# A new order of one step in a six-layer attention part: reciprocals ahead of the norms, projections among scores and exponentials

### What is the reference?

```python
DEPTH, HEADS, DIM_HEAD, WINDOW, QK_SCALE = 6, 16, 64, 32, 8.0

def attn_layer(x, Wqkv, qs, ksc, Wo):
    q, k, v = split(x @ Wqkv)                 # 16 heads of 64
    q = l2norm(q) * qs
    k = l2norm(k) * ksc
    q = q * cos * scale + rotate_half(q) * sin * scale
    k = k * cos * inv + rotate_half(k) * sin * inv
    out = local_attention(q, k, v)            # window of 32 looks at itself and the one before
    return out @ Wo

def local_attention(q, k, v):
    sim = jnp.einsum('bhwie,bhwje->bhwij', bq, bk2) * QK_SCALE
    sim = jnp.where(mask, -jnp.finfo(sim.dtype).max, sim)
    attn = jax.nn.softmax(sim, -1)
    return jnp.einsum('bhwij,bhwje->bhwie', attn, bv2)

def ffn_layer(x, g, bln, W1, b1, W2, b2):
    xn = (x - mu) / jnp.sqrt(var + 1e-05) * g + bln
    a, gate = jnp.split(xn @ W1 + b1, 2, -1)
    return a * jax.nn.gelu(gate, approximate=False) @ W2 + b2
```

### Which lines change?

TensorE, VectorE and ScalarE get a new order of the same instructions within a step. On VectorE the denominators' reciprocals come ahead of the norms of n + 1, the first rotary product comes ahead of the maxima, and the addition of the feed-forward bias is taken out of `feed_norm` and put behind the second gate. On TensorE the projection chunks move up among the transposes, scores and shifts, the four value chunks are spread over the second half, and the denominators come between the value matmuls, where each now waits for the exponentials. On ScalarE the squares stand among the evacuations, gelus and exponentials, and all eight numerators come after the last exponential. No arithmetic is added or taken away.

```diff
@@ project_v (TensorE)
                     if k == 0:
                         if not is_first(n):
-                            pe.wait_ge(p3_ready, ONE + 8 * n)
+                            pe.wait_ge(p3_ready, ONE + 8 * n - 4)
                         pe.wait_ge(wv_loaded, 16 * l + 16)
                         pe.wait_ge(xs_ready, ONE + n + 1)
+                    if k == 2 and not is_first(n):
+                        pe.wait_ge(p3_ready, ONE + 8 * n)
@@ denominators (TensorE)
+                if part == 0:
+                    pe.wait_ge(p3_ready, ONE + 8 * n + 8)
@@ step (TensorE)
-                turn(n, range(4))
+                turn(n, (0,))
                 if with_feed:
                     feed1(bb, n - 1)
-                if with_next:
-                    project_qk(la, n + 1, 0)
-                turn(n, range(4, 8))
+                project(0)
+                turn(n, range(1, 5))
+                project(1)
+                turn(n, range(5, 8))
                 maxima(n, 0)
-                if with_next:
-                    project_qk(la, n + 1, 1)
-                maxima(n, 1)
                 if with_feed:
                     feed2(n - 1)
+                maxima(n, 1)
+                hidden(0)
+                project(2)
+                hidden(1)
                 scores(n, 0)
-                if with_feed:
-                    feed3(lb, n - 1, 0)
-                    feed3(lb, n - 1, 1)
                 turn_maxima(n)
-                if with_next:
-                    project_qk(la, n + 1, 2)
-                if with_feed:
-                    feed3(lb, n - 1, 2)
+                hidden(2)
                 shifts(n, 0)
+                project(3)
                 scores(n, 1)
-                shifts(n, 1)
-                if with_next:
-                    project_qk(la, n + 1, 3)
-                    project_qk(la, n + 1, 4)
+                project(4)
                 if with_feed:
                     feed4(n - 1)
-                for i in range(8):
-                    if i == 1 and with_feed:
-                        pe.wait_ge(rf_done, n + 3)
+                shifts(n, 1)
+                project(5)
+                value_chunks(0)
+                project(6)
+                values(n, 0)
+                project(7)
+                if with_feed:
+                    pe.wait_ge(rf_done, n + 3)
+                values(n, 1)
+                value_chunks(1)
+                denominators(n, 0)
+                values(n, 2)
+                values(n, 3)
+                denominators(n, 1)
+                for i in range(4, 8):
                     values(n, i)
-                    if with_next and i in PROJECT_BESIDE:
-                        project_qk(la, n + 1, PROJECT_BESIDE[i])
-                for part in range(2):
-                    denominators(n, part)
-                if with_next:
-                    project_v(la, n + 1, range(2))
+                value_chunks(2)
                 spread_reciprocals(n, with_next)
-                if with_next:
-                    project_v(la, n + 1, range(2, 4))
+                value_chunks(3)
                 combine(l, n)
@@ step (VectorE); products(k) is multiply(n + 1, k)
+                products(0)
                 maxima(n, 0)
                 maxima(n, 1)
                 negate(n)
-                for k in range(8):
-                    if with_next:
-                        multiply(n + 1, k)
-                    if with_feed:
-                        if k in (1, 2, 3):
-                            feed_gate(n - 1, k - 1)
-                        if k == 4:
-                            feed_add(lb, bb, n - 1)
-                    if with_next and k == 4:
-                        squares(n + 1, 0)
+                if with_feed:
+                    feed_gate(n - 1, 0)
+                products(1)
+                if with_feed:
+                    feed_gate(n - 1, 1)
+                    feed_bias(bb)
+                    feed_gate(n - 1, 2)
+                products(2, 3, 4, 5)
+                if with_feed:
+                    feed_add(lb, bb, n - 1)
+                if with_next:
+                    squares(n + 1, 0)
+                products(6, 7)
                 if with_next:
                     squares(n + 1, 1)
+                reciprocals(n)
+                if with_next:
                     norms(n + 1)
-                reciprocals(n)
                 combine(b, n)
@@ step (ScalarE); squares(k) is square(n + 1, k), gelu(c) is feed_gelu(n - 1, c)
-                evacuate(n, range(4))
-                if with_next:
-                    square(n + 1, 0)
-                evacuate(n, range(4, 8))
-                if with_next:
-                    square(n + 1, 1)
+                evacuate(n, range(7))
+                squares(0)
+                evacuate(n, (7,))
                 if with_feed:
                     feed_in(n - 1)
-                    feed_gelu(n - 1, 0)
-                    feed_gelu(n - 1, 1)
+                squares(1)
+                gelu(0)
+                squares(2)
+                gelu(1)
                 shift_maxima(n)
-                if with_next:
-                    square(n + 1, 2)
-                if with_feed:
-                    feed_gelu(n - 1, 2)
+                gelu(2)
                 if is_first(n):
                     act.wait_ge(p3_zero, ONE + 1)
                 act.wait_ge(sp_done, ONE + 4 * n)
-                for m in range(4):
-                    probabilities(n, 0, m)
-                if with_next:
-                    square(n + 1, 3)
-                    square(n + 1, 4)
-                for i in range(4):
-                    probabilities(n, 1, i)
-                    numerators(n, i)
-                    if with_next and i in PROJECT_BESIDE:
-                        square(n + 1, PROJECT_BESIDE[i])
-                for i in range(4, 8):
+                probabilities(n, 0, 0)
+                squares(3)
+                probabilities(n, 0, 1)
+                squares(4)
+                probabilities(n, 0, 2)
+                probabilities(n, 0, 3)
+                squares(5)
+                probabilities(n, 1, 0)
+                probabilities(n, 1, 1)
+                squares(6)
+                probabilities(n, 1, 2)
+                probabilities(n, 1, 3)
+                squares(7)
+                for i in range(8):
                     numerators(n, i)
```

More of the change, by code:

```diff
@@ L642, in program @@
         spread_bank = [M[0], M[1], F, bank[1]]
-        PROJECT_BESIDE = {0: 5, 2: 6, 3: 7}
         score_tiles = [(E0, E1), (E2, F)]
@@ L858, in step, with project, value_chunks, hidden @@
                 with_feed, with_next = not is_first(n), not is_last(n)
+                def project(*chunks):
+                    if with_next:
+                        for k in chunks:
+                            project_qk(la, n + 1, k)
+                def value_chunks(*chunks):
+                    if with_next:
+                        project_v(la, n + 1, chunks)
+                def hidden(c):
+                    if with_feed:
+                        feed3(lb, n - 1, c)
                 if with_next:
@@ L994, in feed_norm, with feed_bias @@
                 dve.sem_inc(fn_ready, 1)
+            def feed_bias(b):
                 link(v.tensor_tensor(r[:, 2 * b:2 * b + 2, :], r[:, 2 * b:2 * b + 2, :],
@@ L1039, in step, with products @@
                     tables(la)
+                def products(*chunks):
+                    if with_next:
+                        for k in chunks:
+                            multiply(n + 1, k)
+                products(0)
                 maxima(n, 0)
@@ L1076, in last_dve @@
                 feed_gate(LAST, c)
+            feed_bias(3)
             feed_add(DEPTH - 1, 3, LAST)
@@ L1141, in step, with squares, gelu @@
                 with_feed, with_next = not is_first(n), not is_last(n)
+                def squares(*chunks):
+                    if with_next:
+                        for k in chunks:
+                            square(n + 1, k)
+                def gelu(c):
+                    if with_feed:
+                        feed_gelu(n - 1, c)
                 if with_next:
                     shift_x(n + 1)
-                evacuate(n, range(4))
-                if with_next:
-                    square(n + 1, 0)
-                evacuate(n, range(4, 8))
-                if with_next:
-                    square(n + 1, 1)
+                evacuate(n, range(7))
+                squares(0)
+                evacuate(n, (7,))
                 if with_feed:
                     feed_in(n - 1)
-                    feed_gelu(n - 1, 0)
-                    feed_gelu(n - 1, 1)
+                squares(1)
+                gelu(0)
+                squares(2)
+                gelu(1)
                 shift_maxima(n)
-                if with_next:
-                    square(n + 1, 2)
-                if with_feed:
-                    feed_gelu(n - 1, 2)
```

(1 more changed line is left out.)

### What did one profiled run look like?

One profiled execution on the slowest core, in us unless ns is written; L12 is line 12 of the kernel. 1 busy time (PEld: TensorE's weight loads), 2 busy tenths in 40 slices (PEclk: granted clock), 3 DMA queues, 4 the chain that ended last, 5 costly groups with the idle time before them and its releaser, 6 DMA issues.

```text
span 2727.5 us, 60696 instructions
## 1 busy us (share of the span) xinstructions
PE 2121.9 (78%) x25646; PEld 1279.0 (47%) x25646; DVE 1346.8 (49%) x3229; ACT 970.9 (36%) x1580; POOL 429.6 (16%) x134
## 2 busy tenths in 40 slices
PE   4969886998997875496777777877777787777776
PEld 1436533553333344132555555555555455555545
DVE  6551255334334442456555555555555555555553
ACT  0423332221221222042444444444544444454443
POOL 0000000000000002202323232222223222223230
PEclk9989867987997776598888888898988888988988
DMA  7001000000000002010000000000000000000000
GB/s 206 1 16 31 16 1 17 24 24 1 1 1 31 1 1 74 20 52 1 2 2 25 18 3 17 15 14 2 25 18 3 17 12 16 2 25 18 2 2 9
DMA packets 45061, 52.23 MB, mean 19 GB/s; under 512 B 5248, under 2 KB 38992, under 8 KB 43776
## 3 DMA queue, kind: packets, MB, share of 16 engines
q1 hardware_dynamic: 43776, 46.32, 5.6%
q0 software_dynamic: 1024, 2.10, 0.3%
HBM read 44.67 MB, written 3.74 MB: 18 GB/s over the span
## 4 chain that ended last, share of the span: by engine, by line
PE 60%; DVE 17%; ACT 12%; issue 8%; DMA 1%; POOL 1%; SPq 1%; DVEq 0%; ACTq 0%; POOLq 0%
ACT arena L1124 5%; PE single L681 4%; PE double L1618 4%; PE single L1408 4%; PE mixed L819 3%; PE double L711 3%; PE mixed L845 3%; PE double L1449 3%; PE double L728 3%; PE mixed L1476 2%; PE single L1404 2%; PE mixed L852 2%; DVE small L952 2%; DVE arena L947 2%; ACT arena L1094 2%
## 5 line engine op out<-in xcount | busy, mean ns | idle before, releaser
L1197 POOL TENSOR_TENSOR arena<-arena 128x2048 f32<-128x2048 f32 x48 | 217.6, 4534 | 915.2 <-DVE arena L943 915.2
L1833 DVE TENSOR_REDUCE mx<-single 128x2 f32<-128x512 f32 (+1 forms) x320 | 208.1, 664 | 181.1 <-PE single L1408 178.4
L2115 ACT ACTIVATE arena<-double 128x1024 f32<-128x1024 f32 (+1 forms) x160 | 148.5, 982 | 303.1 <-PE double L1457 303.1
L942 DVE TENSOR_TENSOR arena<-single,arena 128x512 f32<-128x512 f32 x192 | 132.3, 689 | 246.5 <-ACT arena L1094 239.0
L681 PE MATMUL single<-arena 128*128 128x512 f32 x384 | 222.6, 674 | 5.4 <-DVE arena L943 4.5
L1124 ACT ACTIVATE arena<-double 32x1024 f32<-32x1024 f32 x192 | 194.5, 1013 | 3.8
L1201 POOL TENSOR_TENSOR arena<-arena 128x2048 f32<-128x2048 f32 x48 | 172.6, 3617 | 77.4 <-DVEq L954 77.4
L1210 POOL DMA_INDIRECT slots_in<-arena x16 | 15.5, 971 | 1040.6 <-DVEq L1980 1036.0
L784 PE MATMUL mixed<-arena 128*64 128x160 f32 (+1 forms) x1536 | 133.6, 316 | 30.6 <-ACT arena L1124 30.2
L1094 ACT ACTIVATE arena<-single 128x512 f32<-128x512 f32 x192 | 111.9, 595 | 112.6 <-PE single L681 112.0
L1408 PE MATMUL single<-arena 32*128 32x256 bf16 (+1 forms) x640 | 142.4, 311 | 11.3 <-DVEq L1826 5.9
(11 more groups left out here) (289 smaller groups left out, 3974.7 us busy)
## 6 DMA issues: line engine op xcount, KB each, us to landing
arena<-in_w SPq DMA_DIRECT2D x32, 256.0 KB, 3.2
arena<-relb_line SPq DMA_DIRECT2D x2, 3072.0 KB, 21.8
arena<-in_l_wqkv SPq DMA_DIRECT2D x6, 1024.0 KB, 5.4
arena<-in_l_wqkv SPq DMA_DIRECT2D x6, 512.0 KB, 4.3
arena<-in_l_wo SPq DMA_DIRECT2D x6, 512.0 KB, 3.8
arena<-in_w SPq DMA_DIRECT2D x16, 176.0 KB
arena<-in_l_w SPq DMA_DIRECT2D x6, 384.0 KB, 3.1
arena<-in_cb SPq DMA_DIRECT2D x1, 2016.0 KB
```

Source lines behind the costliest of these rows:

```text
L1197: gp.tensor_tensor(t1[:, j, :], t1[:, j, :], t2[:, j, :], ALU.add).then_inc(pool_step, 1)
L1833: v.tensor_reduce(mx[:, qt, 2 * hp:2 * hp + 2], bank[i % 2].rearrange("p (h k) -> p h k", h=2)[:, :, seen_keys(p, qt)], AX.X, ALU.max).the ...
L2115: a_(probs[:, s, 2 * d:2 * d + 2, :].rearrange("p k (h q) -> p (k h) q", h=2)[:, :, queries], double[d][:].rearrange("p k (h q) -> p (k h) ...
```

### What were the times without the change?

| what | us |
|---|---|
| median of 3 runs | 2722.7 (2719.4 to 2730.42) |
| the profiled execution | 2729.65 |
| its span in the profile | 2727.5 |
| TensorE matmul busy (PE) | 2121.9 (78%) |
| TensorE weight load busy (PEld, overlaps PE) | 1279.0 (47%) |
| VectorE busy (DVE) | 1346.8 (49%) |
| ScalarE busy (ACT) | 970.9 (36%) |
| GpSimd busy (POOL) | 429.6 (16%) |

### Did it help?

The kernel now needs 11.2% less time.

The changed kernel takes 2416.35 us (median; 2411.97 to 2425.41) against 2721.05 us for the kernel before: a ratio of 0.8883, 95% interval 0.8843 to 0.8922.

What follows compares the result with a forecast made beforehand. No engine is full; a chain hopping between engines bounds the step. Gains of 2.2 + 5 = 7.2 us a step over 23 periods, about 165 us, take 2722.7 to about 2560 us, range 2490 to 2645.

Steps and rivals of the forecast that it cites:

- The two waits of TensorE that it named: On TensorE each step: 5.66 us for the reciprocal, to leave the path; 3.83 us for the third gate, mostly to go.
- The payment that it expected in return: On VectorE, the four combining products now stand behind the norms, so part of the 5.8 us taken off the path returns.
- the swap at 2.2 us a step: On VectorE, reciprocals ahead of norms: end of squares to first combining product goes from 9.8 to 7.6 us, 2.2 saved.
- at most 13 us could be won: TensorE is busy 46.0 of each 59.0 us period, so its own work leaves at most 13 us a period to win.
- 5 us for earlier products: Projections among scores and exponentials: VectorE's 5.12 us and TensorE's 3.83 us waits mostly go; overlapping, estimated 5 us a step.
- The risk that was named: In-order queues block one another, products end late, each step grows 1.5 us: about 2757 us; chance of slower 0.06.

### Why the time fell by nearly twice what was forecast

**The main cause.** TensorE stood idle twice in a step, 5.5 us for the reciprocals behind the norms (126.4 us in all) and 3.8 us for the third feed-forward gate behind a late rotary product (84.1 us in all, in 22 steps), and after each wait it ran its next matmuls at half clock (granted clock 0.50, that is 1.2 GHz). The change removes both. Moving the reciprocals alone made the old kernel 116 us faster, moving the third gate alone 106 us, and the two moves together, both on VectorE, 213 of the 305 us.

**Where the forecast was right.** It was to be a gain, and the bound was told rightly: no engine was full, and a chain between engines set the step. The two waits of TensorE that it named were the ones that fell. The payment that it expected in return came too: the combining products stand behind the norms, and TensorE now waits 38.3 us in all for them.

**The first term that failed: the swap at 2.2 us a step.** With the reciprocals alone moved ahead of the norms, a period of the old kernel fell from 59.0 to 53.8 us, which is 5.2 us. The term counted the path on VectorE with the old lengths of its instructions: from the end of the squares to the first combining product 9.8 us were to become 7.6, and 5.7 were measured. It left out two things. The first is the first instruction of the norms, which had taken 2.45 us and took 0.52 with the swap alone. In the old order it began while a GpSimd addition ran, and ended only when that did (1813.28 and 1813.23 us in the step shown); with 1.76 us of reciprocal ahead of it, most of what is left of the addition passes first. That the addition holds it up is read from these ends, which lie 0.04 to 0.07 us apart in all 24 steps of the old kernel, the changed one and the one with the swap alone; no run was made without the addition. The Trainium skill, page "SBUF — State Buffer", section "SBUF: two separate sides", says that the port pair shared by VectorE and GpSimd is an exclusive lock held for a whole instruction; these ends agree with that. The second is the clock: the spreading and the value matmuls behind it ran at half clock, and with the swap alone the combination began 6.5 us after the squares instead of 13.3. On the other side the term left out a payment: with the swap alone, the next step's transposes came to wait 20.8 us in all, up to 1.3 us at a time, for GpSimd's scaling by the later norms.

**The clock, missing from every term.** The forecast took TensorE's 46.0 busy us a period as fixed, so that at most 13 us could be won. They were not fixed: the same matmuls take 42.0 us at a granted clock of 0.98 instead of 0.89, which is 4.0 of the 13.1 us won. That the clock was a cost of its own, and no mere companion of the waits, was shown by filling the old kernel's wait for the reciprocals with ten useless matmuls a step: it became 70 us faster, and the spreading matmuls behind the wait fell from 668 to 399 ns each, at a granted clock of 1.00 instead of 0.50. The Trainium skill, page "TensorE: Matmul & The Clock Gate", section "What's actually happening", tells of a gate that lets through all or half of the pulses by how busy the engine has been; the granted clocks of 0.50 and 1.00 in these stretches agree.

**The second term that failed: 5 us for earlier products.** The new order with the norms put back ahead of the reciprocals took 49.9 us a period instead of 59.0, some 9 us less: 6.2 us of TensorE's idle time and 3.0 us of its busy time. The forecast's 5 us stood for two waits, 5.12 us of VectorE ahead of a late product and 3.83 us of TensorE for the third gate, and put nothing for the half clock of the feed-forward matmuls behind that gate. With the gate alone moved ahead of the late product, a period of the old kernel fell by 59.0 - 54.5 = 4.5 us: 2.4 us of idle time, as part of the wait went over to projections that wait for products (41.6 us in all), and 2.1 us of busy time, as those feed-forward matmuls fell from 415 to 275 ns each. VectorE still idled 4.74 us ahead of the late product. What counts is what stands behind such a wait in the queue and whom it holds up. So the gate is worth about what the forecast gave to the whole term, and the other half had no place in it. A part of that is the place of the squares: in the changed kernel with squares 3 and 4 back behind four exponentials, 46 us of the gain were lost, and TensorE waited 42.0 us in all for products.

**The risk that was named did not come.** The in-order queues could have blocked one another and made each step 1.5 us longer; in the changed kernel TensorE's largest wait but the combining products' is 24.4 us in all, and for nothing that the profile shows.

**What stays open.** Some 95 us separate the old kernel with both VectorE moves (2511.6 us) from the changed one. TensorE's idle time falls from 7.5 to 3.8 us a period between them, which is 85 us of it. Among the waits that vanish are that of projections for products (40.3 us) and that of the transposes for GpSimd's scaling (20.7 us). How the 95 us divide among the places of the projections, transposes, value chunks, denominators and numerators was not tried one by one.

### What carries over to other kernels?

Before an idle engine's time is counted as a cost, look at what stands behind it in its own queue and who waits for that: here two moves on one engine, with no work taken away, gave 213 us. The waits of 5.5 and 3.8 us on TensorE cost more than their length, since the matmuls behind them ran at half clock: read the granted clock of the stretch behind a wait, and add that to the sum. And when an instruction is moved on VectorE, look at what GpSimd does at its old and new place, as its length may change.

### What was not expected of the hardware?

Ten added matmuls a step made a kernel faster (2722.3 to 2652.8 us), since they kept the granted clock at 1.00 over the spreading, where it had fallen to 0.50. And one and the same VectorE instruction of 128x64 elements took from 0.22 to 2.46 us: in all 24 steps of three kernels it ended 0.04 to 0.07 us after the GpSimd addition that ran when it began. The reduction of 128x2048 elements ahead of it, beside the same addition, kept its 2.27 to 2.29 us.
